# Four column groups instead of one in the values step of the first cross-attention

## The edit

The four heads j of a group u go to four column groups, PSUM partitions 32j to 32j+31, and each column group is accumulated over the four groups u of the batch. Where a head's 8 columns stand in its block of Vblk, and the order of the spread inverses and of the rows of Wo, follow that.

```diff
         for j in range(HU):
-            ins = pe.matmul(t.O[p][32 * u:32 * u + 32, 0:T], t.Vblk[p][:, 32 * (HU * u + j):32 * (HU * u + j) + 32],
-                            t.PT[u % 2][0:KL, j * 128:(j + 1) * 128], start=(j == 0), stop=(j == HU - 1))
+            ins = pe.matmul(t.O[p][32 * j:32 * j + 32, 0:T], t.Vblk[p][:, 32 * (HU * u + j):32 * (HU * u + j) + 32],
+                            t.PT[u % 2][0:KL, j * 128:(j + 1) * 128], start=(u == 0), stop=(u == U - 1))
         ins.then_inc(s["av_done"], 1)
...
-        act.activation(t.spread.rearrange("p (h d) -> p h d", h=H), t.inverse.unsqueeze(2).to_broadcast([128, H, XHD]),
+        act.activation(t.spread.rearrange("p (j u d) -> p u j d", j=HU, u=U),
+                       t.inverse.rearrange("p (u j) -> p u j", u=U).unsqueeze(3).to_broadcast([128, U, HU, XHD]),
                        ACT.Copy).then_inc(s["inv_ready"], 1)
...
-        for j in range(HU):
-            own = t.Vblk[p].rearrange("k (u c) -> k u c", u=U)[:, :, (32 + XHD) * j:(32 + XHD) * j + XHD]
-            head = m.V01[0:KL, bass.ds(b * 2 * D, D)].rearrange("k (u c) -> k u c", u=U)[:, :, XHD * j:XHD * (j + 1)]
-            ins = act.activation(own, head, ACT.Copy)
+        for u in range(U):
+            own = t.Vblk[p].rearrange("k (u j c) -> k u j c", u=U, j=HU)[:, u, :, XHD * u:XHD * (u + 1)]
+            heads = m.V01[0:KL, bass.ds(b * 2 * D + 32 * u, 32)].rearrange("k (j c) -> k j c", j=HU)
+            ins = act.activation(own, heads, ACT.Copy)
         ins.then_inc(s["vblk_ready"], 1)
...
-        "x0Wq": i["L0_xattn_Wq"], "x0Wo": i["L0_xattn_Wo"], "x0bq": i["L0_xattn_bq"][:, None],
+        "x0Wq": i["L0_xattn_Wq"],
+        "x0Wo": i["L0_xattn_Wo"].reshape(U, HU, XHD, D).transpose(1, 0, 2, 3).reshape(D, D), "x0bq": i["L0_xattn_bq"][:, None],
```

## What the kernel has to compute

```python
def _L0_xattn_ref(queries, keys, values, mask, Wq, bq, Wk, bk, Wv, bv, Wo, bo):
    ...
    q = split_heads(queries @ Wq + bq)
    k = split_heads(keys @ Wk + bk)
    v = split_heads(values @ Wv + bv)
    scores = jnp.einsum('bhqd,bhkd->bhqk', q, k) / jnp.sqrt(jnp.float32(HD))
    scores = jnp.where(mask, jnp.float32(-1000000000000000.0), scores)
    attn = jax.nn.softmax(scores, axis=-1)
    ctx = jnp.einsum('bhqk,bhkd->bhqd', attn, v)
    ctx = ctx.transpose(0, 2, 1, 3).reshape(b, sq, d)
    return ctx @ Wo + bo
```

## The kernel as it stood

| what | value |
|---|---|
| median of 3 runs | 1169.16 us (1167.46 to 1169.28) |
| profiled execution, its span | 1166.8 us |
| TensorE matmul busy | 1094.3 us (94%) |
| TensorE weight load busy | 935.1 us (80%) |
| VectorE, ScalarE, GpSimd busy | 621.8, 657.3, 327.2 us |
| first cross-attention, values products (L752) | 318.6 to 488.1 us |
| share of the chain of waits, by engine | PE 88%, DVE 5%, issue 3%, ACT 2% |

### One profiled run, no edit

How to read it: one execution, slowest core, us unless ns; L and a number is a source line. 1 busy time by engine, 2 the same in 40 slices (tenths; PEclk the granted TensorE clock), 3 DMA queues, 4 the chain that set the end, 5 groups by cost and what they waited for, 6 DMA issues and landing times.

```text
span 1166.8 us, 25029 instructions
## 1 busy us (share of the span) xinstructions
PE 1094.3 (94%) x8258; PEld 935.1 (80%) x8258; DVE 621.8 (53%) x1682; ACT 657.3 (56%) x2470; POOL 327.2 (28%) x233
## 2 busy tenths in 40 slices
PE   4999999998799999889999999899999997976998
PEld 3888888886577777669999999688888886755997
DVE  4666556655565555565631212556566554666443
ACT  3767666765376766444444444466676664643443
POOL 1222222222677667210000000322222223311322
PEclk9999999999899999969999999899999999867999
DMA  5222212225100000000000000000000000100000
GB/s 200 72 55 72 72 54 54 72 72 189 72 1 1 0 0 0 1 1 1 1 1 1 1 1 1 1 2 1 0 0 0 0 1 7 56 1 1 9 9 19
DMA packets 40027, 32.09 MB, mean 28 GB/s; under 512 B 34450, under 2 KB 35748, under 8 KB 39332
## 3 DMA queue, kind: packets, MB, share of 16 engines
q1 hardware_dynamic: 39364, 27.49, 7.4%
q0 software_dynamic: 608, 3.88, 0.9%
HBM read 21.92 MB, written 9.44 MB: 27 GB/s over the span
## 4 chain that ended last, share of the span: by engine, by line
PE 88%; DVE 5%; issue 3%; ACT 2%; POOL 1%; DMA 0%; DVEq 0%; ACTq 0%; SPq 0%; POOLq 0%
PE PJ L359 10%; PE PJ L1355 10%; PE S L373 6%; PE MX L416 5%; PE S L378 5%; PE TP L386 5%; PE OV L403 3%; PE S L80 3%; PE OV L407 3%; PE S L82 3%; PE S L81 3%; PE OV L1590 3%; PE OV L752 3%; PE PJ L752 2%; PE TP L742 2%
## 5 line engine op out<-in xcount | busy, mean ns | idle before, releaser
L469 ACT ACTIVATE arena<-S,small 128x128 f32<-128x128 f32 x512 | 180.9, 366 | 159.9 <-DVE small L560 159.8
L652 POOL TENSOR_TENSOR arena<-arena,small 128x512 f32<-128x512 f32 x128 | 134.0, 1047 | 369.7 <-DVE small L566 369.7
L560 DVE TENSOR_REDUCE small<-S 128x4 f32<-128x512 f32 x128 | 88.1, 689 | 110.0 <-PE S L373 55.3
L359 PE MATMUL PJ<-XTs,wqkv 128*128 128x128 f32 x1024 | 139.2, 286 | 3.2 <-ACT XTv L502 1.3
L359 PEld LDWEIGHTS PJ<-XTs,wqkv 128*128 128x128 f32 x1024 | 129.6, 198 | 12.4 <-issue 1.8
L1355 PEld LDWEIGHTS PJ<-W,arena 128*128 128x128 f32 x1024 | 122.7, 192 | 5.0 <-ACT arena L1422 0.3
L1355 PE MATMUL PJ<-W,arena 128*128 128x128 f32 x1024 | 123.2, 275 | 0.0
L820 ACT ACTIVATE arena<-S,small 128x120 f32<-128x120 f32 x256 | 88.8, 359 | 50.5 <-DVE small L892 50.4
L554 DVE COPY arena<-PJ 64x512 f32<-64x512 f32 x128 | 109.8, 858 | 12.3 <-PE PJ L359 10.3
L469 ACT ACTIVATION_READ_ACCUMULATOR arena<-S,small 128x1 f32 x512 | 104.6, 204 | 0.0
L232 POOL TENSOR_TENSOR rstd<-st,consts 128x12 f32<-128x12 f32 (+1 forms) x12 | 19.7, 1644 | 275.5 <-DVE st L224 275.5
(11 more groups left out here) (279 smaller groups left out, 2351.2 us busy)
## 6 DMA issues: line engine op xcount, KB each, us to landing
v_scratch<-arena SPq DMA_DIRECT2D x16, 512.0 KB, 2.6
arena<-v_scratch SPq DMA_DIRECT2D x16, 512.0 KB, 4.2
W<-in_W SPq DMA_DIRECT2D x2, 2048.0 KB, 10.5
wqkv<-in_wqkv POOLq DMA_DIRECT2D x1, 1536.0 KB, 6.7
W<-in_w13T POOLq DMA_DIRECT2D x1, 1152.0 KB, 5.8
X<-in_x SPq DMA_DIRECT2D x1, 1024.0 KB, 4.9
out<-X SPq DMA_DIRECT2D x4, 256.0 KB, 2.2
ctxT<-in_ctxT SPq DMA_DIRECT2D x1, 960.0 KB, 10.1
```

Source lines behind the costliest of these rows:

```text
L359: ins = pe.matmul(bank[:, c * T:(c + 1) * T], w[:, chunk * 128:(chunk + 1) * 128], t.xT[p], start=True, stop=True)
L469: ins = act.activation(t.P[u][:, j * 128:(j + 1) * 128], m.S[u % 2][:, j * 128:(j + 1) * 128], ACT.Exp, bias=t.negmax[u][:, j:j + 1], accu ...
L560: v.tensor_reduce(t.negmax[u], m.S[u % 2][:, :].rearrange("p (j k) -> p j k", j=HU), AX.X, ALU.max, negate=True).then_inc(s["negmax_ready" ...
L652: po.tensor_tensor(P, P, t.inverse[u].unsqueeze(2).to_broadcast([128, HU, 128]), ALU.mult)\
```

## On the chip

New time over old: 0.9834, so faster.

The changed kernel takes 1151.72 us in the median of four runs (1145.47 to 1167.15); the kernel before takes 1168.91 us. The ratio is 0.9834, with a 95% interval of 0.9805 to 0.9864, which is 1.4 to 2.0% faster. The runs of the changed kernel scatter with TensorE's mean granted clock (1145.47 us at 0.964, 1149.83 at 0.957, 1153.62 at 0.951), and runs that are longer at a lower clock still, here 1167.15 us at 0.940 and further down 1172.18 us at 0.936, are left out of the ratios. The profiled execution is the one of 1145.47 us.

What follows compares the result with a forecast made beforehand. TensorE was taken to bound the stretch from 320 to 480 us. 64 x (0.99 - 0.59) = 25.6 us less, with 2 to 3 us back for softmax waits, gave 1169 - 23 = 1146 us, range 1140 to 1157.

Steps and rivals of the forecast that it cites:

- Its direction: Whole kernel: faster than before, chance 0.92; within 0.2% 0.05, slower 0.03.
- its place: The TensorE-bound stretch from 320 to 480 us, in the values step, whose eight pieces take 0.99 us.
- its main cause: Values step on TensorE: products of neighbouring heads in different column groups overlap in part; 0.99 us becomes 0.59 us.
- the overlap: Values step: 0.59 us in place of 0.99, as in the second attention layer; 64 steps save 25.6 us.
- what is given back: Same stretch: TensorE stays the bound but now and then waits for the softmax; 2 to 3 us of the saving lost.
- The feared way to lose: Values step: TensorE drains before each head, 0.42 us a head, 1.68 us a step; 44 us more, 1213 us; slower 0.03.

## Afterwards

### Why the prediction was right, and where it was not

The forecast was 1146 us (1140 to 1157) and faster; measured are 1151.72 us, a ratio of 0.9834. Its direction, its place and its main cause hold. Two of its terms were wrong and nearly cancelled: the overlap was sized 14.7 us too small, and what is given back some 16 us too small. That the time came out so close is luck.

**The main cause.** Products that follow each other into different column groups of the array overlap, and TensorE bounded the stage. With TensorE's products alone put back to one group, and all else of the change kept, the kernel took 1168.77 us, a ratio of 0.9997 to the kernel before: the whole gain is in these products. That run also put back the order in which they are added up, but the number of column groups is what counts: with two groups the step of a slot (the eight instructions of four heads) takes 0.56 us where products are added up and 0.59 us in the second attention layer, where none are, against 0.99 us in one group and 0.36 us in four.

**The size of the overlap was too small.** The prediction took 0.59 us for the new step, from the second attention layer, on the ground that "two instructions of one head still share a group", so that four groups would overlap no more than two. The step takes 0.36 us: 64 steps x (0.99 - 0.36) = 40.3 us less TensorE work, not 25.6. With the products put into two groups in turn the step took 0.56 us, so four are better than two. In the trace the first four of the eight instructions start within 20 ns and the other four 133 to 154 ns after the first; in one group they start 108 to 134 ns apart. Eight instructions are eight rounds in one group, four in two, two in four. The trace of the second attention layer could have told: its eight instructions start in four pairs, one of each group, most pairs 5 to 8 ns apart and the others some 35.

The Trainium skill, in "TensorE: Matmul & The Clock Gate", Part 3 (Packing small matmuls), has small-M products run together when each output has its own 32 partitions, and gives 2.38 times for three tiles. The runs here agree in kind: 0.99 / 0.56 = 1.8 times in two groups, 0.99 / 0.36 = 2.75 times in four.

**What is given back was sized far too small.** The prediction gave back 2 to 3 us for waits on the softmax, and expected TensorE to stay the bound at about 9.4 us a batch. By its new load TensorE needs 11.0 - 4 x 0.63 = 8.48 us; the batch takes 9.72. Over the stage 40.3 us were to be had and 21.2 were got: 19 us went back. Most of them, some 16 us, went not to ScalarE, whose busy time the prediction compared, but to a hold. VectorE's normalisation of later tokens, 0.255 us before, takes 2.29 us, since it now begins 1.2 us into a 3.4 us GpSimd product and ends only with it. Row maxima, exponentials and TensorE's next scores wait behind it, and so does the ScalarE copy that lets GpSimd begin its next two products, the second of which holds the next normalisation: a ring of waits, 9.73 us long, without TensorE's values step in it. With that one instruction moved a slot later the kernel took 1130.76 us (0.9682), with GpSimd's product cut to one head of 16 it took 1130.71 us (0.9675), and in both a batch took 8.47 us with TensorE busy throughout: the 8.48 that the sum gives. The stage then took 143.4 and 143.7 us in place of 159.7. The 3 us that are still missing are lost in the first two batches, which save about 1 us in place of 5; why was not tried. The same cut in the kernel before, where the normalisation is not held, gained nothing (1168.77 us, 0.9999): the hold came with the shorter TensorE step. The step that failed was to compare sums of busy time, 112.65 us of ScalarE against 137 of TensorE, and to conclude that TensorE stays the bound. Sums show that no engine is full; they don't show where an engine's order puts an instruction against another engine's.

The Trainium skill, in "SBUF — State Buffer", section "Who interferes with whom", says that VectorE and GpSimd share a port pair, that `tensor_scalar` can be in a mode that takes both ports, and that the second to issue then waits for the whole instruction of the first. The trace agrees: the normalisation ends 0.08 us after GpSimd's product, whether it began 1.2 us into it, as with four column groups, or 1.4 us, as with two. Which mode the instruction was in, no run here shows.

**The feared way to lose** was that TensorE drains at each change of column group, 44 us more. It did not come: the first instructions of the four heads start about 7 ns apart.

About 2 us of the profiled difference (23.1 against the stage's 21.2 us) lie outside the stage, where the code is the same; runs of the changed kernel differ by more than that among themselves (1145.47 to 1153.62 us), and the 2 us are not explained further.

### What to carry to other kernels

Products with few output columns that stand next to each other should go to as many column groups as there are products, accumulated across steps if need be (here 0.99 us in one group, 0.56 in two, 0.36 in four); the first piece to read is how far apart their starts are. When the work of an engine that was never idle gets shorter, look in the timeline for short VectorE instructions that lie next to long GpSimd ones: the phase between them can shift, and here 0.25 us became 2.29 us. After such a change, look for a ring of waits that leaves the shortened engine out; here moving one instruction by a slot brought the half of the gain that the ring had kept (ratio 0.9682 in place of 0.9834).

### What the runs showed of the hardware that was not expected

Alternating full-width transposes with 32-column products on TensorE was dearer than leaving all products in one group. Issued one by one between products, a transpose took 0.26 us in the chain (the first of a slot 0.11) in place of 0.11, a head's pair of instructions 0.34 us in place of about 0.25 in one group, and the kernel 1219.44 us, 4.3% over the kernel before. Why the switch costs this much was not tried.

A held VectorE instruction shows in the profile as busy, not as waiting. The changed kernel's VectorE is 85.02 us busy in 100, and with GpSimd's long product cut to one head it is 75.16, although more batches then fall into the 100 us (a batch takes 8.47 us and not 9.72). Only the length of the single instruction, 2.29 against 0.25 us, gives it away.

Of VectorE's instructions in that stretch only the normalisation was held. Row maxima (0.66 us), copies of the transposed probabilities (0.68 us) and reciprocals (0.24 us) took as long inside GpSimd's long product as they do with that product cut to one head. So not every short VectorE instruction beside a long GpSimd one is at risk.
